# Attention features and numerators tile by tile, and reordered weight and table loads, in an eight-core transformer layer kernel

## The diff under test

Five things change. The numerator loop takes one tile at a time, alternating between the two banks, and each bank is released after its own scaling. The query features are made with the half of the features as the outer loop, and the numerators wait for all of them. The causal attention's loads are issued in another order without waits between those of one buffer, and its products wait for a buffer's last load. The rope tables and a row of biases come as float32 through GpSimd's queue instead of bf16 through SyncE's. The fused norm statistics take a shorter formula. The products that read the row of biases wait for it, and the two sets of products from the latents wait for `vl_wb2`; those lines are left out below.

```diff
-    crow_d = dram_in("crow", [1, 2048], BF16)
-    ropec = dram_in("ropec", [128, S], BF16)
-    ropes = dram_in("ropes", [128, S], BF16)
-    ropec2 = dram_in("ropec2", [128, S], BF16)
-    ropes2 = dram_in("ropes2", [128, S], BF16)
+    crow_d = dram_in("crow", [1, 2048])
+    ropec = dram_in("ropec", [128, S])
+    ropes = dram_in("ropes", [128, S])
+    ropec2 = dram_in("ropec2", [128, S])
+    ropes2 = dram_in("ropes2", [128, S])
...
-    p.dma("sync", CROW[:, :], APx(crow_d, 0, [[2048, 1], [1, 2048]]), s_ld)
+    v_crow = p.dma("gpsimd", CROW[:, :], APx(crow_d, 0, [[2048, 1], [1, 2048]]),
+                   s_gld)
...
-                a_op("activation", out=STAT[:, 0:16], in_=STAT[:, 48:64],
-                     func=AF.Sqrt, wait=[(s_dv, s_dv.v)])
+                v_op("tensor_scalar", STAT[:, 16:32], STAT[:, 48:64],
+                     1.0 + RMS_EPS, RMS_EPS * LN_EPS, ALU.mult, ALU.add,
+                     wait=[(s_dv, s_dv.v)])
+                p.drain("vector")
+                vdf = s_dv.v
+                a_op("activation", out=STAT[:, 0:16], in_=STAT[:, 16:32],
+                     func=AF.Sqrt, wait=[(s_dv, vdf)])
                 vaf = s_ac.v
-                v_op("scalar_tensor_tensor", STAT[:, 16:32], STAT[:, 64:80],
-                     RMS_EPS, STAT[:, 0:16], ALU.mult, ALU.add,
+                v_op("reciprocal", STAT[:, 96:112], STAT[:, 0:16],
                      wait=[(s_ac, vaf)])
-                p.drain("vector")
-                v_op("reciprocal", STAT[:, 0:16], STAT[:, 16:32])
-                p.drain("vector")
-                v_op("tensor_mul", STAT[:, 16:32], STAT[:, 64:80], STAT[:, 0:16])
-                p.drain("vector")
-                v_op("tensor_mul", STAT[:, 96:112], STAT[:, 80:96], STAT[:, 16:32])
...
-                v_eq_lb = {}
-                for lb in range(4):
-                    for mc2 in range(2):
-                        bk = 6 + ((2 * lb + mc2) % 2)
+                for mc2 in range(2):
+                    for lb in range(4):
+                        bk = 6 + (lb % 2)
                         w0 = p.use(f"ps{bk}") + [(s_dv, v_sq)]
                         mm(PS[bk][:, :], ORFT[hsl, 128 * mc2:128 * mc2 + 128],
                            SCB[hsl, 512 * lb:512 * lb + 512], start=True, stop=True,
@@ -648,41 +647,29 @@
                                      eqo + 2048 * mc2 + 512 * lb + 512],
                              in_=PS[bk][:, :], func=AF.Exp, wait=[(s_mm, vm)])
                         p.release(f"ps{bk}", s_ac)
-                    v_eq_lb[lb] = s_ac.v
                 v_eq = s_ac.v
 
-                for lp in range(8):
-                    vms = []
-                    for j in range(2):
-                        l = 2 * lp + j
-                        bank = PS[j]
-                        w0 = (p.use(f"ps{j}") +
-                              [(s_ac, v_eq_lb[l // 4]), (s_dv, v_c), (s_ac, v_g)])
-                        for mc2 in range(2):
-                            mm(bank[:, 0:65],
-                               SCA[:, eqo + 2048 * mc2 + 128 * l:
-                                   eqo + 2048 * mc2 + 128 * l + 128],
-                               SCA[:, kvo + 65 * mc2:kvo + 65 * mc2 + 65],
-                               start=(mc2 == 0), stop=False,
-                               wait=(w0 if mc2 == 0 else ()))
-                        mm(bank[:, 0:65], SCF[0:1, 128 * l:128 * l + 128],
-                           SCA[0:1, 16642:16707], start=False, stop=True)
-                        vms.append(s_mm.v)
-                    v_op("reciprocal", SM0[:, 0:1], PS[0][:, 64:65],
-                         wait=[(s_mm, vms[0])])
-                    v_op("reciprocal", SM0[:, 1:2], PS[1][:, 64:65],
-                         wait=[(s_mm, vms[1])])
-                    p.drain("vector")
-                    for j in range(2):
-                        l = 2 * lp + j
-                        v_op("tensor_scalar_mul",
-                             SCB[:, 6144 + 128 * l + 64 * hh:
-                                 6144 + 128 * l + 64 * hh + 64],
-                             PS[j][:, 0:64], SM0[:, j:j + 1],
-                             wait=(p.use("pairout") if j == 0 else ()))
-                    p.drain("vector")
-                    p.release("ps0", s_dv)
-                    p.release("ps1", s_dv)
+                for l in range(NT):
+                    bk = l % 2
+                    bank = PS[bk]
+                    w0 = p.use(f"ps{bk}") + [(s_ac, v_eq), (s_dv, v_c), (s_ac, v_g)]
+                    for mc2 in range(2):
+                        mm(bank[:, 0:65],
+                           SCA[:, eqo + 2048 * mc2 + 128 * l:
+                               eqo + 2048 * mc2 + 128 * l + 128],
+                           SCA[:, kvo + 65 * mc2:kvo + 65 * mc2 + 65],
+                           start=(mc2 == 0), stop=False,
+                           wait=(w0 if mc2 == 0 else ()))
+                    mm(bank[:, 0:65], SCF[0:1, 128 * l:128 * l + 128],
+                       SCA[0:1, 16642:16707], start=False, stop=True)
+                    vm = s_mm.v
+                    v_op("reciprocal", SM0[:, 0:1], bank[:, 64:65], wait=[(s_mm, vm)])
+                    p.drain("vector")
+                    v_op("tensor_scalar_mul",
+                         SCB[:, 6144 + 128 * l + 64 * hh:6144 + 128 * l + 64 * hh + 64],
+                         bank[:, 0:64], SM0[:, 0:1], wait=p.use("pairout"))
+                    p.drain("vector")
+                    p.release(f"ps{bk}", s_dv)
...
-        vk0 = cast_load(WB1[:, 4096:6144], wkvd, D, LAT, s_wl[1],
-                        wait=p.use("wb1"))
-        vl_lat = cast_load(WB1[:, 6144:8192], wqd, D, LAT, s_wl[1],
-                           wait=[(s_wl[1], vk0)])
-        vl_wb1 = cast_load(WB1[:, 0:4096], wropek, D, 512, s_wl[1],
-                           wait=[(s_wl[1], vl_lat)])
-        vl_wku = cast_load(WB2[:, 0:2048], wku_p, LAT, 1024, s_wl[2],
-                           wait=p.use("wb2"))
-        vl_wqc = cast_load(WB2[:, 2048:4096], wq_c, LAT, 1024, s_wl[2],
-                           wait=[(s_wl[2], vl_wku)])
-        vl_wb2 = cast_load(WB2[:, 4096:6144], wvu, LAT, D, s_wl[2],
-                           wait=[(s_wl[2], vl_wqc)])
-        p.dma("sync", WB0[:, 0:2048], APx(ropec, 0, [[S, 128], [1, S]]), s_tb,
-              wait=p.use("wb0"))
-        p.dma("sync", WB0[:, 2048:4096], APx(ropes, 0, [[S, 128], [1, S]]), s_tb)
-        p.dma("sync", WB0[:, 4096:6144], APx(ropec2, 0, [[S, 128], [1, S]]), s_tb)
-        vl_tbl = p.dma("sync", WB0[:, 6144:8192], APx(ropes2, 0, [[S, 128], [1, S]]),
-                       s_tb)
-
-        for (wb, woff, swl, wv_, dsto) in ((WB1, 4096, s_wl[1], vl_lat, 0),
-                                           (WB1, 6144, s_wl[1], vl_lat, 4096)):
+        cast_load(WB1[:, 0:4096], wropek, D, 512, s_wl[1], wait=p.use("wb1"))
+        cast_load(WB1[:, 4096:6144], wkvd, D, LAT, s_wl[1])
+        vl_wb1 = cast_load(WB1[:, 6144:8192], wqd, D, LAT, s_wl[1])
+        cast_load(WB2[:, 0:2048], wku_p, LAT, 1024, s_wl[2], wait=p.use("wb2"))
+        cast_load(WB2[:, 2048:4096], wq_c, LAT, 1024, s_wl[2])
+        vl_wb2 = cast_load(WB2[:, 4096:6144], wvu, LAT, D, s_wl[2])
+        vt0 = p.dma("gpsimd", WB0[:, 0:2048], APx(ropec, 0, [[S, 128], [1, S]]),
+                    s_tb, wait=p.use("wb0"))
+        vt1 = p.dma("gpsimd", WB0[:, 2048:4096], APx(ropes, 0, [[S, 128], [1, S]]),
+                    s_tb, wait=[(s_tb, vt0)])
+        vt2 = p.dma("gpsimd", WB0[:, 4096:6144], APx(ropec2, 0, [[S, 128], [1, S]]),
+                    s_tb, wait=[(s_tb, vt1)])
+        vl_tbl = p.dma("gpsimd", WB0[:, 6144:8192],
+                       APx(ropes2, 0, [[S, 128], [1, S]]), s_tb,
+                       wait=[(s_tb, vt2)])
+
+        for (wb, woff, swl, wv_, dsto) in ((WB1, 4096, s_wl[1], vl_wb1, 0),
+                                           (WB1, 6144, s_wl[1], vl_wb1, 4096)):
```

More of the change, by code:

```diff
@@ L269, in build_nc @@
     p.drain("vector")
-    v_orf0 = p.dma("gpsimd", ORFT[:, :], APx(orft_d, 0, [[MF, 128], [1, MF]]), s_gld)
+    v_orf0 = p.dma("gpsimd", ORFT[:, :], APx(orft_d, 0, [[MF, 128], [1, MF]]),
+                   s_gld, wait=[(s_gld, v_crow)])
     v_op("tensor_scalar_mul", ORFT[:, :], ORFT[:, :], S1A, wait=[(s_gld, v_orf0)])
@@ L487, in build_v_half_a @@
                 if half == 0 and l == 0:
-                    w0 += [(s_dv, v_xnt), (s_wl[2], v_wv)]
+                    w0 += [(s_dv, v_xnt), (s_wl[2], v_wv), (s_gld, v_crow)]
                 for c in range(ND):
@@ L706, in phase_attn_a @@
                 bank = PS[bk]
-                w0 = p.use(f"ps{bk}") + [(s_tp, v_ya), (s_wl[2], v_wo)]
+                w0 = p.use(f"ps{bk}") + [(s_tp, v_ya), (s_wl[2], v_wo),
+                                         (s_gld, v_crow)]
                 for c in range(ND):
@@ L811, in phase_mla @@
                     bank = PS[bk]
```

(9 more changed lines are left out.)

## The program it belongs to

```python
q_phi = _apply_kernel(q, orf)      # (exp(proj - norm) + EPS) / sqrt(m), m = 256
k_phi = _apply_kernel(k, orf)
kv = jnp.einsum('bhlm,bhld->bhmd', k_phi, v)
ksum = jnp.sum(k_phi, axis=2)
num = jnp.einsum('bhlm,bhmd->bhld', q_phi, kv)
den = jnp.einsum('bhlm,bhm->bhl', q_phi, ksum)
out = num / den[..., None]
...
x = x + attn_a(layernorm(x))       # linear attention, 16 heads of 64
x = x + ffn(layernorm(x))          # rmsnorm, causal attention with latents and rope, rmsnorm, experts
x = x + attn_b(layernorm(x))
x = x + ffn(layernorm(x))
```

## Baseline

| | before |
|---|---|
| time, median of 2 runs | 8004.93 us (7971.8 to 8038.06) |
| the profiled execution's own time | 7495.17 us |
| its span, slowest core | 7493.0 us |
| PE busy | 5193.5 us (69%) |
| DVE busy | 2476.7 us (33%) |
| ACT busy | 1405.1 us (19%) |
| granted TensorE clock, mean | 0.80 |
| the chain that ended last | PE 61%, DVE 12%, issue 9%, ACT 8%, DMA 5% |

### Its profile

The page is one execution under the profiler, slowest core; times in us unless marked ns, Lnnn a source line. Parts: engine busy times, 40 slices in busy tenths (PEclk is TensorE's granted clock), DMA queues, the critical chain, the costliest instruction groups (busy, mean ns, idle before and its releaser), DMA issues.

```text
span 7493.0 us, 83279 instructions; the slowest of 8 cores (7477.7 to 7493.0 us)
## 1 busy us (share of the span) xinstructions
PE 5193.5 (69%) x21856; PEld 2063.2 (28%) x21856; DVE 2476.7 (33%) x5348; ACT 1405.1 (19%) x2392; POOL 260.7 (3%) x435
## 2 busy tenths in 40 slices
PE   3556555566564487999997675465564677999996
PEld 1222222111111233444443322111111333444442
DVE  3333325522423422222222555423323423222221
ACT  1211210144243101111111000243242101111110
POOL 0000000000001000000000000000000000000000
PEclk9556567667666698999999877677676788999998
DMA  3000022000102521222221221000102441222223
GB/s 81 4 6 15 6 40 65 12 10 8 26 10 50 114 47 22 42 49 34 35 46 34 45 32 56 13 11 12 21 12 63 99 68 23 34 36 44 34 34 90
DMA packets 278192, 277.58 MB, mean 37 GB/s; under 512 B 181649, under 2 KB 188177, under 8 KB 277778
## 3 DMA queue, kind: packets, MB, share of 16 engines
q0 software_dynamic: 84336, 162.75, 12.6%
q1 hardware_dynamic: 193442, 109.50, 6.1%
HBM read 287.73 MB, written 63.05 MB: 47 GB/s over the span
## 4 chain that ended last, share of the span: by engine, by line
PE 61%; DVE 12%; issue 9%; ACT 8%; DMA 5%; DVEq 3%; SPq 1%; ACTq 0%; POOL 0%; POOLq 0%
PE PS L214 61%; ACT SCF L224 6%; DVE SCF L219 3%; DVE XNT L219 2%; DVEq L73 2%; DVE SCB L219 2%; DVE SM L219 2%; DVE SCA L219 1%; ACT SCA L224 1%; DVE STAT L219 1%; DMA d_lo<-SCB 1%; DMA SCA<-d_y 1%; DMA sp_x<-R 1%; SPq L78 1%; DMA STAT<-wrout 1%
## 5 line engine op out<-in xcount | busy, mean ns | idle before, releaser
L214 PE MATMUL PS<-XNT,WB 128*128 128x512 bf16 x9472 | 2080.6, 383 | 80.7 <-ACT SCA L224 50.9
L214 PEld LDWEIGHTS PS<-XNT,WB 128*128 128x128 bf16 x9472 | 933.3, 99 | 1221.0 <-issue 125.7
L214 PE MATMUL PS<-WB,SCA 128*128 128x512 bf16 x4864 | 1088.0, 386 | 239.8 <-DMA SCA<-d_y 154.0
L224 ACT ACTIVATE SCF<-PS,SM 128x512 bf16<-128x512 f32 (+3 forms) x1280 | 772.3, 622 | 1100.0 <-PE PS L214 1025.3
L214 PE MATMUL PS<-SCF,SCA 128*128 128x512 bf16 x1280 | 615.9, 481 | 411.5 <-DVE SCF L219 199.4
L224 ACT ACTIVATE SCA<-PS 128x512 bf16<-128x512 f32 x768 | 444.8, 595 | 2238.0 <-PE PS L214 1994.5
L219 DVE TENSOR_TENSOR SCA<-SCA,PS 128x512 bf16<-128x512 bf16 x512 | 352.4, 688 | 1429.0 <-PE PS L214 1324.8
L214 PEld LDWEIGHTS PS<-WB,SCA 128*128 128x128 bf16 x4864 | 479.2, 99 | 839.4 <-issue 294.8
L214 PE MATMUL PS<-XNT,SCA 128*128 128x512 bf16 x1280 | 626.1, 504 | 11.7 <-DVE SM L219 9.5
L219 DVE SCALAR_TENSOR_TENSOR R<-PS,STAT,R 128x512 f32<-128x512 f32 x448 | 315.8, 747 | 506.0 <-PE PS L214 506.0
L214 PE MATMUL PS<-IDENTB,SCF 128*128 128x128 bf16 x768 | 97.4, 305 | 505.5 <-DVE SCF L219 505.5
(11 more groups left out here) (122 smaller groups left out, 2639.6 us busy)
## 6 DMA issues: line engine op xcount, KB each, us to landing
WB<-wg_r POOLq DMA_DIRECT2D x28, 1024.0 KB, 13.3
WB<-wu_r POOLq DMA_DIRECT2D x28, 1024.0 KB, 23.4
WB<-wd_r POOLq DMA_DIRECT2D x28, 1024.0 KB, 12.5
sp_x<-R SPq DMA_DIRECT2D x8, 2048.0 KB, 17.6
R<-sp_x POOLq DMA_DIRECT2D x8, 2048.0 KB, 28.2
R<-x SPq DMA_DIRECT2D x4, 2048.0 KB
SCA<-XNT SPq DMA_DIRECT2D x32, 256.0 KB, 2.9
d_yraw<-SCF POOLq DMA_DIRECT2D x128, 64.0 KB, 1.9
```

The source lines that it names most:

```text
L214: return e.matmul(out_ap, lhsT, rhs, start=start, stop=stop, tile_position=tp)
L224: return getattr(e, name)(*a, **kw)
```

## A guess before measuring

It took hand-overs between TensorE and VectorE in the first attention as the bound: 83 us removed less 15 for the exponentials makes 68 off 8004.93, so 7937 us, range 7865 to 8010.

## On the chip

The kernel now needs 0.75% less time.

| | before | after |
|---|---|---|
| time, median | 7922.97 us (7494.01 to 8151.68, 10 runs) | 7788.76 us (7439.31 to 8115.62, 11 runs) |
| ratio after / before | | 0.9925, 95% interval 0.9902 to 0.9947 |
| profiled execution, cores 0 to 3, median span | 7481.1 us | 7425.7 us |
| granted TensorE clock, the same cores | 0.804 | 0.808 |

The change makes the kernel 0.75% faster. In many executions of either kernel the cores of one die or of both run at a lower granted clock (in one execution of the kernel after, 0.735 to 0.739 and 8004.1 to 8012.8 us on cores 0 to 3, 0.805 to 0.807 and 7426.7 to 7442.5 us on the others), so the two medians are mixtures; the ratio leaves those executions out, and it is what is explained here.

The account below looks back on a forecast made before the run.

Parts of the forecast that it names:

- The hand-overs as the bound: First attention, 16 heads of 16 tiles: TensorE and VectorE wait on each other; two tiles take about 1.6 us instead of 2.26.
- The cycle of one bank: Numerator loop: products 0.54 us, reciprocal 0.17, pause 0.16, one scaling 0.24 to 0.28, return 0.46; about 1.6 us.
- its start, 8004.93 us: Time of the kernel before, from which the forecast subtracted 68 us, called 0.8% of it.
- the 83 us for the loops: First attention's numerator loops: two tiles in about 1.6 us instead of 2.26, times 128 pairs, removes 83 us.
- The wait for the last exponential: Start of each head's loop: the first tile waits for ScalarE's last exponential, some 0.95 us later, 16 times, 15 us added.
- The loads, the tables and the statistics: Weight and table loads change order and kind but lie off the path; shorter statistics save about 2 us.
- 3 at most lost to the bias row: Bias row ahead of the first loads: costs 3 us at most.
- The strongest way to the other side: Numerator loop: banks don't overlap, each tile runs 1.6 us alone, a pair 3.2 us, kernel 8142 us; no separate chance given.

## Afterwards

### Why the prediction was right in its direction and wrong in its time

**The main cause.** The kernel is 0.75% faster because the numerator loop of the first attention gives each PSUM bank (the buffer that TensorE writes) back after its own scaling, so that TensorE fills one bank while VectorE empties the other. The 16 loops took 274.2 us before and 207.7 after; with the new loop put alone into the old kernel they took 207.7, and the stretch from the first reciprocal to the last scaling fell by 66.3 us. With one bank in place of two in the changed kernel, and nothing else touched, they took 401.7 us and the kernel lost 197. So the overlap is the cause, and not the smaller number of operations between drains; VectorE even had 11.5 us more to do (276.50 us busy in the attention of core 1 against 265.02). What no run separates is how much of the 66 us a paired loop would have kept if it had released each bank by itself.

**The hand-overs as the bound: right.** The forecast was that TensorE and VectorE wait for each other in a loop of small operations, one pair of tiles taking 2.26 us with no overlap, and that two tiles would take about 1.6 us. Measured between three reciprocals: 1.62 us, and 1.65 on average over a head ((12.98 - 0.61) / 15 = 0.825 us a tile, where 0.61 us is one reciprocal, pause and scaling). The cycle of one bank that it added up, 1.6 us, was measured by itself with one bank: 1.58 us in a plain stretch.

**Which steps failed.** Two terms of the sum missed. The one that put the time outside the range is its start, 8004.93 us, the level of the kernel before, which measured 7922.97; it is taken up under "The time itself". The one that was wrong about the change is the 83 us for the loops.

**"Times 128 pairs this removes 83 us": the mis-sized term.** The loops gave 66.5 us. A head has 8 pairs but only 7 times from one pair to the next; the first wait for the products and the last scaling are paid whatever the pace. Seven of them, at 2.27 us ((17.14 - 1.26) / 7, where 1.26 us is from a pair's first reciprocal to the end of its second scaling), against 15 steps of 0.825 make 15.9 - 12.4 = 3.5 us a head, and the last pair's 1.26 us against the last tile's 0.61 adds 0.65: 4.16 us a head instead of the 5.2 of the forecast. The price per pair was right to within some hundredths of a microsecond; the count and the ends of the loop were not. By this working the shortfall of 16.5 us is some 4 us of price and the rest of count and ends.

**The wait for the last exponential: right, sized a little low.** The forecast gave it 0.95 us a head, 15 us; the query features took 1.10 us longer a head, 17.6 us over 16. The forecast took the 0.75 us by which the last exponential ended after TensorE's start and added 0.2 us for the hand-over, a figure for which it had no row; after the change TensorE started 0.35 us after that exponential (702.00 to 702.35 us), and 0.75 + 0.35 is the 1.10. When each numerator waited only for its own quarter, in the changed order of the features, the 1.10 us went away entirely.

**The loads, the tables and the statistics: right.** The forecast set them near 0. With them changed and the attention as before, the ratio was 1.0027 (0.9967 to 1.0087). The forecast's 2 us saved by the statistics and 3 at most lost to the bias row came from no row; with both in place and the attention as before, the first reciprocal came 0.6 us earlier, which is less than the cores of one execution differ. The causal attention's first three weights were issued at 930 to 934 us of the changed kernel (core 1), while the heads still ran, and the rest of the loads at 1114 to 1142; neither TensorE nor VectorE waited for any of them there, so their order doesn't matter there.

**The strongest way to the other side** was that the banks don't overlap, at 3.2 us a pair. It didn't happen: VectorE's own work on a tile fits into the time in which the other bank is being filled and handed over, and its idle time between tiles was 0.16 to 0.23 us in the stretch read. With all tiles in one bank that case was made, and a head's loop took 25.1 us, 3.2 us for two tiles.

**The time itself.** The sum was -68 us (0.8%), cores 0 to 3 of the two profiled executions showed -57 in the mean, and the ratio 0.9925 on the 8004.93 us from which the forecast started would be 7945 us, within its range. The median of after was 7788.76 us, outside of 7865 to 8010, because the level that the forecast started from doesn't hold still: ten executions of the kernel before spread from 7494.01 to 8151.68 with a median of 7922.97, 82 us under the 8004.93, and eleven of the changed kernel from 7439.31 to 8115.62. Set off from 7922.97, the same range would have been 7783 to 7928 and held 7788.76, though narrowly, and by luck: the two medians are 134 us apart, over twice what the change gives on cores 0 to 3. The right sizes for the loops and the exponentials would have moved the forecast up, away from the median measured. The profile of before had the sign of it: the profiled execution of before took 7495.17 us, 6% under the two timed ones, and all eight of its cores agreed to 0.2%. A range of 145 us around the median of two such times was too narrow, though a wider one would have said nothing more of the change.

**What stays open.** The stretches with the projections between head pairs took 3.9 us less after (149.2 us), but not with the loop alone (153.2), and with all tiles in one bank, whose instructions are otherwise those of the changed kernel, they took 152.1. So these stretches differ by 2.8 us between two kernels with the same instructions in them. The granted clock's rise in them comes at another moment in each kernel (below); that this makes the difference was not tried. The 3.4 us less behind the attention are no more than what the kernel with the new loop alone showed in the other direction, with the instructions of before.

### What to carry to other kernels

When a loop of tiny operations alternates between two engines, release each buffer by its own last reader. Grouping two tiles cost more here than the drain it saved, as both buffers came free together: a pair took 2.27 us grouped and 1.65 apart. Price such a loop as the larger of one buffer's whole cycle divided by the number of buffers and the slower engine's own work per tile (here 1.58 / 2 = 0.79 us and 0.77 us; 0.81 was measured in a plain stretch), and count the steps between tiles, not the tiles. Where a wait is moved from the first part of an input to the last, check what ran under it: here 1.1 us sixteen times, a quarter of what the better loop gave.

### What the runs showed of the hardware

**Hand-over times.** With one bank every link stands bare: 0.54 us from TensorE's start on a tile (three products of 65 columns) to VectorE's reciprocal, and 0.50 us from the end of the scaling to TensorE's next start (229.25 + 0.28 = 229.53 to 230.03), around two VectorE operations of 0.17 and 0.28 us. The products are recorded until 228.65 + 0.23 = 228.88, so 0.11 us before the reciprocal, 0.09 between the two operations and the 0.50 behind them, 0.70 of the 1.58 us, are time in which neither engine is recorded as busy.

**A pause at fixed places.** In the changed loop on core 1 one scaling came after 0.44 us without a releaser, where its neighbours came after 0.16, and the tiles behind it ran on late:

```profile
706.94 0.17 DVE L219 RECIPROCAL SM<-PS 128x1 f32<-128x1 f32 x1 [0.19 <-PE PS L214]
707.54 0.28 DVE L219 TENSOR_SCALAR SCB<-PS,SM 128x64 bf16<-128x64 f32 x1 [0.44 <-issue]
```

It is no accident of this execution. This is the scaling of the sixth tile of the tenth head, and it waits there on every core, 0.47 us on the even ones and 0.44 on the odd, in the changed kernel, with the new loop alone, with the waits by quarter and with one bank. Of the 256 scalings of each of these kernels eight wait so, for 0.37 to 0.53 us, always the same eight (the sixth tile of the first head, the fifth of the second, the first of the third and so on); in the two kernels with the paired loop no scaling waits over 0.3 us. What holds them goes with the place in the program, not with the time or the data of a core; the cause wasn't tried. Taken together they are 2.6 us over 240 steps, 0.01 us a tile, a part of why a tile averages 0.825 us where the plain stretch shows 0.81.

**TensorE's clock in this stage.** The small products run at a granted clock of 0.50 (1.2 GHz) in the windows read, and the projections begin at it. Windows of 3 us of the kernel with the new loop alone, core 1, whose projections begin at 277.85 us (us, then busy time of PE, PEld, DVE, ACT, POOL, granted clock, DMA share, GB/s):

```profile
278.00:281.00 3.00, 3.00 (x8) 1.03 (x7) 0.45 (x2) 0.00 (x0) 0.00 (x0) 0.50 0.46 102
281.00:284.00 3.00, 3.00 (x10) 1.03 (x8) 0.75 (x1) 0.00 (x0) 0.00 (x0) 0.61 0.32 73
284.00:287.00 3.00, 3.00 (x15) 1.37 (x14) 1.50 (x2) 0.00 (x0) 0.00 (x0) 1.00 0.00 0
```

Until about 283.3 us, 5.5 us in, TensorE is busy throughout but gets through 8 to 10 products in 3 us; after it 15. In the kernel before, the same projections began at 285.82 and the full clock came at about 289.5 us, 3.7 us in instead of 5.5, and the stretch was 1.1 us shorter (15.98 us between the heads against 17.07). So a stage at the seam between sparse and dense work moved by a microsecond without any change in it, and this is the scale of the differences left open above. The Trainium skill, in "TensorE: Matmul & The Clock Gate", Part 1, under "Wait — 56ns, not 53.3ns?", gives 426.7 and 215.7 ns from one product of 512 columns to the next at the two levels. The trace agrees at both: in the same projections the starts are 426 to 427 ns apart before the rise (the first two 401) and 215 to 217 behind it.
